# RWKV time mix: neighbour differences on VectorE, carried sums by a two-source operation, x loaded one turn sooner

**Profile.** The page is one execution under the profiler, slowest core; times in us unless marked ns, Lnnn a source line. Parts: engine busy times, 40 slices in busy tenths (PEclk is TensorE's granted clock), DMA queues, the critical chain, the costliest instruction groups (busy, mean ns, idle before and its releaser), DMA issues.

```text
span 4897.8 us, 63978 instructions; the slowest of 8 cores (4878.7 to 4897.8 us)
## 1 busy us (share of the span) xinstructions
PE 3935.3 (80%) x19456; PEld 1663.7 (34%) x19456; DVE 2424.9 (50%) x3917; ACT 2369.0 (48%) x3378; POOL 832.9 (17%) x638
## 2 busy tenths in 40 slices
PE   3776776999969995688869699975878999648886
PEld 1332332444434442233324333322333333213333
DVE  5888884556522332555533334453333444446653
ACT  3454443454520000444422599963328999434443
POOL 3545453000000223011100001130000111200111
PEclk9888997999989997788979699987888999769888
DMA  6111218622254657323220300016121000532222
GB/s 134 52 52 67 89 48 180 164 104 87 86 153 170 214 211 164 109 106 109 73 95 1 87 1 1 1 30 160 69 53 36 1 1 1 115 116 88 104 90 91
DMA packets 144442, 430.08 MB, mean 88 GB/s; under 512 B 18160, under 2 KB 18160, under 8 KB 144112
## 3 DMA queue, kind: packets, MB, share of 16 engines
q1 hardware_dynamic: 113008, 369.34, 21.6%
q0 software_dynamic: 31104, 56.64, 7.5%
HBM read 339.80 MB, written 125.83 MB: 95 GB/s over the span
## 4 chain that ended last, share of the span: by engine, by line
PE 61%; DVE 14%; issue 9%; DMA 7%; ACT 6%; SPq 2%; POOL 1%; DVEq 0%; ACTq 0%; POOLq 0%
PE FpK L889 9%; PE FpK L921 9%; PE L1DpoR L1644 4%; PE L0DpoR L1644 4%; PE L1Dpsc L1609 4%; PE L0Dpsc L1609 4%; PE L0pQ L1392 2%; PE L1pQ L1392 2%; PE FpR L904 2%; PE GpG L1199 2%; PE HpG L1199 2%; PE L1DpoD L1644 1%; PE L0DpoD L1644 1%; PE GpG L1222 1%; PE HpK L1211 1%
## 5 line engine op out<-in xcount | busy, mean ns | idle before, releaser
L1551 ACT ACTIVATE Lptb<-L0Dpsc 128x1024 bf16<-128x1024 f32 x544 | 506.5, 1078 | 71.3 <-PE L0Dpsc L1602 56.8
L1551 ACT ACTIVATE Lptb<-L1Dpsc 128x1024 bf16<-128x1024 f32 x544 | 506.4, 1079 | 68.9 <-PE L1Dpsc L1602 55.3
L921 PE MATMUL FpK<-Ffv,Factc 128*128 128x512 bf16 x2048 | 443.7, 380 | 37.1 <-DMA Factc<-actT 37.1
L889 PE MATMUL FpK<-Fmixk,Ffk 128*128 128x512 bf16 x2048 | 458.7, 387 | 1.8 <-DVE Fmixk L733 1.8
L1587 POOL TENSOR_TENSOR Losum<-Losum,Lodg 128x1024 bf16<-128x1024 bf16 x64 | 125.5, 1961 | 1043.0 <-DVE Lodg L1498 1043.0
L748 DVE TENSOR_TENSOR Factb<-Frelu 128x512 bf16<-128x512 f32 x256 | 174.9, 690 | 246.4 <-ACT Frelu L821 246.4
L921 PEld LDWEIGHTS FpK<-Ffv,Factc 128*128 128x128 bf16 x2048 | 200.7, 98 | 280.1 <-issue 39.6
L889 PEld LDWEIGHTS FpK<-Fmixk,Ffk 128*128 128x128 bf16 x2048 | 203.6, 100 | 252.6 <-issue 20.6
L821 ACT ACTIVATE Frelu<-FpK 128x512 f32<-128x512 f32 x256 | 152.1, 597 | 258.0 <-PE FpK L889 199.5
L1644 PE MATMUL L0DpoR<-Lptb,Lvres 128*65 128x512 bf16 x768 | 238.3, 392 | 0.3 <-ACT Lptb L1551 0.3
L1644 PE MATMUL L1DpoR<-Lptb,Lvres 128*65 128x512 bf16 x768 | 238.3, 392 | 0.3 <-ACT Lptb L1551 0.3
(11 more groups left out here) (258 smaller groups left out, 7114.4 us busy)
## 6 DMA issues: line engine op xcount, KB each, us to landing
actT<-Factb SPq DMA_DIRECT2D x64, 512.0 KB, 2.7
Factc<-actT SPq DMA_DIRECT2D x8, 4096.0 KB, 16.8
Axt<-x_in SPq DMA_DIRECT2D x32, 512.0 KB, 8.0
Axr<-x_in SPq DMA_DIRECT2D x32, 512.0 KB, 4.4
z_scr<-Axr SPq DMA_DIRECT2D x32, 512.0 KB, 3.2
Fxt<-z_scr SPq DMA_DIRECT2D x32, 512.0 KB, 6.7
Fzc<-z_scr SPq DMA_DIRECT2D x32, 512.0 KB, 6.0
Fxr<-x_in SPq DMA_DIRECT2D x32, 512.0 KB, 10.6
```

The costliest lines, as they stand in the source:

```text
L889: ins = t.matmul(pK[n % 4][:], M.fk[:, ct, ft * 128:ft * 128 + 128], M.mixk[:, ct, :], start=(ct == 0), stop=(ct == 7))
L921: ins = t.matmul(pK[n % 4][:], M.actc[:, pr, ft // 4, at:at + 128], M.fv[:, ft, nh * 512:nh * 512 + 512], start=(ft == 0), stop=(ft == 31))
L1551: a.activation(M.ptb[:, n % 3].rearrange("p a q -> p (a q)"), psc[n % 2][:].rearrange("p a q -> p (a q)"), AF.Exp).then_inc(S.pt.up(), 1)
```

**Starting point.**

| | us |
|---|---|
| median of 3 runs | 4907.13 |
| the profiled execution, its own time | 4899.35 |
| span of its slowest core | 4897.8 |
| busy over the span: TensorE, VectorE, ScalarE, GpSimd | 3935.3, 2424.9, 2369.0, 832.9 |
| turn from 333.60 to 422.00 (88.40): the same four | 66.71, 73.30, 42.85, 45.48 |
| granted TensorE clock in that turn | 0.86 of full speed |

**Task.**

```python
xn = layer_norm(x, ln1_w, ln1_b)            # x is already a layernorm of the input
lx = time_shift(xn)                         # the token before
k = (xn * time_mix_k + lx * (1.0 - time_mix_k)) @ w_key
v = (xn * time_mix_v + lx * (1.0 - time_mix_v)) @ w_value
r = (xn * time_mix_r + lx * (1.0 - time_mix_r)) @ w_recept
sr = jax.nn.sigmoid(r)
w = jnp.exp(time_decay)
out = wkv(w, time_first, k, v)              # decayed running sums over the tokens
x = x + out * sr @ w_output
```

**Change tried.** The subtractions of `yT` leave GpSimd for VectorE, each one straight ahead of the two mixes of its block. Both copies of the carried sums become a maximum of the value with itself, which has two sources. The load of the x tile for turn p + 2 is issued at the point where that for turn p + 1 was.

```diff
         for r in range(3):
             again(r)
+        load(2)
         for p in range(1, NS + 1):
-            if p + 1 < NS:
-                load(p + 1)
+            if p + 2 < NS:
+                load(p + 2)
...
         def mixes_kv(q, cb):
-            v.wait_ge(S.dif.h, S.dif.b + 8 * q + cb + 1)
+            v.wait_ge(S.yt.h, S.yt.b + 9 * q + cb + 2)
+            if q > 0:
+                v.wait_ge(S.aff.h, S.aff.b + 8 * (q - 1) + cb + 1)
+            v.tensor_sub(M.diff[:, cb, :], M.yT[:, cb, 1:513], M.yT[:, cb, 0:512]).then_inc(S.dif.up(), 1)
             if q > 0 and cb == 0:
                 v.wait_ge(S.v_ps.h, S.v_ps.b + 8 * q)
+            v.wait_ge(S.dif.h, S.dif.b + 8 * q + cb + 1)
             mix(M.mixk, 2, S.mix, cb)
             mix(M.mixv, 3, S.mix, cb)
...
-            v.tensor_copy(ab[:, :, 0:1], M.carry[:, dt, :].unsqueeze(2)).then_inc(S.rl.up(), 1)
+            last = M.carry[:, dt, :].unsqueeze(2)
+            v.tensor_max(ab[:, :, 0:1], last, last).then_inc(S.rl.up(), 1)
...
-                v.tensor_copy(M.carry[:, dt, :].unsqueeze(2), ab[:, :, 512:513]).then_inc(S.ob.up(), 1)
+                v.tensor_max(last, ab[:, :, 512:513], ab[:, :, 512:513]).then_inc(S.ob.up(), 1)
...
-        def differences(q):
-            if q > 0:
-                g.wait_ge(S.aff.h, S.aff.b + 8 * q)
-            for cb in range(8):
-                g.wait_ge(S.yt.h, S.yt.b + 9 * q + cb + 2)
-                g.tensor_sub(M.diff[:, cb, :], M.yT[:, cb, 1:513], M.yT[:, cb, 0:512]).then_inc(S.dif.up(), 1)
...
-        differences(0)
         for q in range(NS):
...
-            if q + 1 < NS:
-                differences(q + 1)
             product(q * 8 + 6)
             product(q * 8 + 7)
```

**Outcome.** New time over old: 0.9942, so faster.

The kernel takes 4880.13 us (median of 5 runs) against 4907.13 us before. The ratio is 0.9942, with a 95% interval of 0.9919 to 0.9965: a gain of 0.6%, about 27 us, where 4805 us was forecast.

A forecast was written before the change was run, and what follows sets the result against it. VectorE was taken to set the pace inside each turn of the first 770 of 4898 us. Gains of 58 (copies), 52 (load) and 0 (differences) make 110 us, less 8 for the clock: 4805 us, range 4778 to 4848.

The forecast's parts named there:

- The copies (58 of 110 us): VectorE's dt steps: two-source operations do not wait for GpSimd, 86.8 us of copies become about 11; 58 us counted as gain.
- strongest rival: Two-source operation waits like the copy, loads move the wait to TensorE, 26 us of subtractions stay: about 4930 us; no separate chance.
- not stretched: VectorE's dt steps: both scans and the products beside them are not lengthened as the two copies (1146 and 497 ns) are.
- The load (52 us): Turn ends: VectorE idles some 74 us for x at six; TensorE is next, so about 8.7 us each return, 52 us.
- The differences (0 us): Subtractions before the mixes cost VectorE 64 times about 0.4 us, 26 us; mixes freed from GpSimd's subtractions pay: 0 counted.
- The clock (8 us taken off for a lower one): TensorE, busier without gaps, gets a lower granted clock (0.86 to 0.92 at the time): 8 us off the gain.

**Why the prediction missed.**

**Main cause.** The gain is VectorE's wait for the next x tile, which is gone at five turn ends. With only the load of x issued one turn sooner, the time-mix stage, the first of the kernel, was 28.5 us shorter, of 32.8 us with everything. The part from which most was hoped, carried sums by a two-source operation, brought nothing: with it alone the stage ended at 768.6 us against 767.5 before, and its operation took 1138 ns against the copy's 1146.

**The copies (58 of 110 us): the step that failed.** The prediction read rightly that the two copies of two numbers wait for GpSimd's running operation. It then supposed that an operation with two sources in SBUF would not, and priced it at 100 ns. It waits the same: in the kernel after, GpSimd's addition ended at 262.71 us and the carried sum's operation at 262.74. With GpSimd's addition to the denominator and product with the reciprocal cut to 8 of 512 columns the same operation took 159 ns in place of 1139, and the stage ended 66.8 us earlier. Of those 66.8 us 48.5 lay in the dt steps, beside the 58 that were forecast, and 17.8 in the turn ends, where the mixes k and v averaged 788 and 774 ns in place of 875 and 897; the busy time of the two small operations fell to 17.3 us, from 86.8 as copies, so 69.5 us where 76 were counted. So the waiting was seen and its size about right, and the cure did not touch the cause. The prediction had this as its strongest rival, the two-source operation waiting just as the copy did, but priced it at 4930 us, with no gain from the load and the subtractions unpaid; it came to 4880. The Trainium skill, "SBUF — State Buffer", section "Who interferes with whom", states that VectorE shares its second pair of SBUF ports with GpSimd under an exclusive lock held for a whole instruction, that a copy in a two-port mode needs the pair, and that an instruction with two SBUF inputs contends with a GpSimd instruction that reads SBUF. The traces here agree: 1139 ns against 159, and the product Ad1n, with one source in PSUM, ran at 0.67 us beside GpSimd.

The trace of before could have told it. In the turns that clear the carried sums with a memset of 60 ns there is no copy of 1.1 us, and from the fourth step on a step is nearly as long. VectorE in the fifth step of a turn with copies, VectorE in the same step of the next turn, with a memset, and GpSimd in that one, kernel before:

```profile
273.70 0.75 DVE L293 SCALAR_TENSOR_TENSOR Amp<-Ad1n,Aeu,Aab 128x512 f32<-128x512 f32 x1
274.37 1.06 DVE L298 COPY Acarry<-Aab 128x2 f32<-128x2 f32 x1
...
276.57 1.27 DVE L285 TENSOR_TENSOR_SCAN Aab<-Adk,Acarry,Ad1n 128x512 f32<-128x512 f32 x1
...
279.12 0.75 DVE L293 SCALAR_TENSOR_TENSOR Amp<-Ad1n,Aeu,Aab 128x512 f32<-128x512 f32 x1
```

```profile
363.09 0.75 DVE L293 SCALAR_TENSOR_TENSOR Amp<-Ad1n,Aeu,Aab 128x512 f32<-128x512 f32 x1
...
363.79 0.06 DVE L296 MEMSET Acarry<- 128x2 f32 x1
...
364.73 2.36 DVE L285 TENSOR_TENSOR_SCAN Aab<-Adk,Acarry,Ad1n 128x512 f32<-128x512 f32 x1
...
368.37 0.75 DVE L293 SCALAR_TENSOR_TENSOR Amp<-Ad1n,Aeu,Aab 128x512 f32<-128x512 f32 x1
```

```profile
363.19 1.60 POOL L457 TENSOR_TENSOR Aden<-Aden,Aab 128x512 f32<-128x512 f32 x1 [2.46 <-DVE Aab L287]
364.75 1.26 POOL L447 TENSOR_TENSOR Amp<-Amp,Aden 128x512 f32<-128x512 f32 x1
```

The wait moved into the scan, an operation with two sources: 2.36 us where it took 1.27 with the copy, ending at 367.09, 1.08 us after GpSimd's product ended (366.01), as if it had stood until then. The step takes 5.28 us (363.09 to 368.37) against 5.42 with the copy (273.70 to 279.12). Only in the first two steps of a turn, where GpSimd has the addition and no product behind it, did the memset bring more than that (4.19 and 4.38 us against 4.98 and 5.16). The prediction called both scans "not stretched" by their means of 1430 and 1255 ns; nine of the 64 first scans, all in the turns with a memset, took 2.36 us.

**The load (52 us).** The mechanism held: x is there in time, and TensorE is next in line 16.0 us after the last addition. The size was off. The prediction read 8.7 us from one turn end of the slowest core and multiplied it by six. There are five such ends; on that core the turns were 8.3, 8.1, 6.1, 5.6 and 5.2 us above the 82.1 us that most turns take with the earlier load, and on core 2 25.7 us in all. Of the 91.4 us in which VectorE idled for x, 48 belonged to the start of the kernel, not 17, and 43 to the five turn ends, not 74 to six. Measured with the earlier load alone: 28.5 us.

**The differences (0 us).** Right in size, and partly by luck, since two misses cancel. The subtractions took 526 ns each and not 400, 34 us in place of 26, and the mixes k and v, which no longer collide with GpSimd's subtractions or wait for them, gave 36 us back. Beside the earlier load the move is worth a further 3 us (the stage ended at 738.1 us with the load alone and at 734.7 with everything), 4 us lost before the first turn included.

**The clock (8 us taken off for a lower one).** The stage shows no lower clock: from 65 us to its end the granted clock was 0.90 or 0.91 of 2.4 GHz before and 0.91 or 0.92 after.

**Added up.** The four terms came to 0, 28.5, 3 and 0 us in place of 58, 52, 0 and 8 off, and some 10 us of the stage's gain were lost behind it: 23 us less mean span, where 102 us were forecast.

**What nobody counted.** 32.8 us gained in the stage are 23.0 at the end. The feed-forward stage, from its first load to the first load of the one behind it, takes 1158.2 us before and 1162.1 after (means of the cores), and the channel mix behind it, from its first load to the start of its last receptance matmul, 500.2 and 504.8. Why is open. With the full change the cores start the feed-forward stage within 3.4 us of each other, and before within 8.7. The two-source operation alone had 1159.6 us with 8.3 us between the cores, GpSimd cut short 1162.4 with 3.9, and the subtractions alone 1156.4 with 17.7; so cores in step might get in each other's way at the memory. But with the earlier load alone it was 1161.9 us, with six cores within 1.7 us and two others 28 us behind, and the single cores of one kernel lie up to 14 us apart (1150.3 to 1164.2 before). No run isolates it.

**What to carry to other kernels.**

A tiny VectorE instruction that takes a microsecond in a profile is likely to be waiting inside itself: lay its end beside the ends of GpSimd's instructions. If they fall together, replacing the instruction by another that reads SBUF in the same way moves nothing, and removing it can move the wait into the next such instruction. What helped here was less work on GpSimd (its two operations on 8 columns: 66.8 us; its subtractions moved: 36 us of mixes). An operation with one source in PSUM did not wait in these traces, but rewriting one that way was not tried. Before a wait is multiplied by the number of turns, count its occurrences and read each of them, and price the wait that stands right behind it.

**What the runs showed of the hardware.**

- A maximum of two numbers per partition, both sources in SBUF, took 159 ns beside a short GpSimd operation and 1139 ns beside one of 512 columns. A copy of the same numbers took 1146 ns. A memset took 60 ns in either case, and a product of 512 columns with one source in PSUM 0.67 us.
- A dt step took 5.42 or 5.60 us in most places of the kernel after, 4.09 us with GpSimd's work on 8 columns. The whole stage was 66.8 us shorter then, twice what the change gained in it; that is what GpSimd's two operations cost the steps and the turn ends together.
- VectorE's eight mixes r took 9.95 us in six of the eight turns of the kernel after and 5.38 us in five turns of the kernel with only the load issued sooner. In one such turn of each, GpSimd's product for the output projection started within 1.4 us of them (307.39 behind 306.60, 306.48 behind 305.17). In the next turn of the latter kernel they took 9.95 us again, with GpSimd starting 1.30 us behind them (388.02 behind 386.72). So two engines that meet in the same place do not always pay the same; what decides it was not isolated.
